# Keeping x resident on chip in a two-layer graph attention kernel, with a shorter adjacency ring

### What does this kernel compute?

```python
def layer_0(h, adj, a):                       # h: 8192 x 64, adj: 8192 x 8192 of 0 and 1 (int32)
    e = h @ a[:D, :] + (h @ a[D:, :]).T
    e = jnp.where(e > 0, e, 0.2 * e)
    attention = softmax(jnp.where(adj > 0, e, -9e15), axis=1)
    return relu(attention @ h)

def layer_1(x, adj, W, a):
    h = x @ W
    e = leaky_relu((h @ a[:F])[:, None] + (h @ a[F:])[None, :], 0.01)
    attention = softmax(jnp.where(adj > 0, e, -1e12), axis=1)
    return elu(attention @ h)

x = layernorm(x + layer_0(x, adj, a0))
x = layernorm(x + layer_1(x, adj, W, a1))
```

### What does the change do?

x gets a buffer of its own, 16 KB a partition, and no longer lies in the ring. The normalised rows x1 of a group are written over the group's x. The buffers `x_res`, `own_x1`, `other_x1` and `sum_group` go, with the eight loads of x that filled the first. The ring has six slots, where it had eight, so a tile's load waits for the tile six before it. The product for u still borrows four slots; the load waits of the first pass and the places of the last pass's masks are fitted to six slots.

```diff
--- before.py
+++ after.py
@@ -58,7 +58,8 @@
 LIFT = 64.0
 EPS = 1e-5
 SLOPES = (0.2, 0.01)
-ADJ_SLOTS, SIGN_SLOTS, PLUS_SLOTS, LOADS = 8, 6, 3, 8
+ADJ_SLOTS, SIGN_SLOTS, PLUS_SLOTS, LOADS = 6, 6, 3, 8
+U_LOAN = 4
 U_SLOTS = 2
 CONSTS = 5 * 16
 WARM_FIRST, WARM_LAST = 24, 36
@@ -84,6 +85,7 @@
 FINAL = FIRST[-1]
 AHEAD = GROUP_STEPS
 COPY = AHEAD - 1
+FREED_FIRST = (GROUPS * BATCHES) % ADJ_SLOTS
 JOINED = LAST[-2] - 1, LAST[-1] - 1
 
 
@@ -130,12 +132,11 @@
         u_rows = sb("u_rows", [P, U_SLOTS + 1, GN])
         u1_row = u_rows[:, U_SLOTS, :]
 
-        free_masks = adj_sb[:, :, :, :].rearrange("p a j i -> p (a j i)")[:, 0:(AHEAD + STEPS1) * SB * GN]\
-            .rearrange("p (t j i) -> p t j i", t=AHEAD + STEPS1, j=SB)
-
-        loans = adj_sb[:, :, :, :].rearrange("p a j i -> p (a j i)").bitcast(FP32)
-        product_u = loans[:, 0:N // 2].rearrange("p (b f) -> p b f", b=BLOCKS)
-        x_sb = loans[:, N // 2:N].rearrange("p (b f) -> p b f", b=BLOCKS)
+        ring_steps = adj_sb[:, :, :, :].rearrange("p a (s j) i -> p (a s) j i", j=SB)
+
+        product_u = adj_sb[:, 0:U_LOAN, :, :].rearrange("p a j i -> p (a j i)").bitcast(FP32)\
+            .rearrange("p (b f) -> p b f", b=BLOCKS)
+        x_sb = sb("x_sb", [P, BLOCKS, F])
 
         product_v = plus_0_flat[:, :].bitcast(FP32)[:, 0:BLOCKS * F]\
             .rearrange("p (b f) -> p b f", b=BLOCKS)
@@ -148,9 +149,6 @@
         elu_exp = stage[:, 1, :, 0:F]
         h_first = stage[:, 0, :, :].rearrange("p b f -> p (b f)")[:, 0:HALF * FP]
         sums_1 = sb("sums_1", [P, 2, GB, FE])
-        x_res = sb("x_res", [P, GB, F])
-        own_x1 = sb("own_x1", [P, GB, F])
-        other_x1 = sb("other_x1", [P, GB, F])
         xt1 = sb("xt1", [P, HALF, P])
         h1 = sb("h1", [P, GB, FE])
         ident = sb("ident", [P, P])
@@ -172,7 +170,6 @@
         vmax_part, vmax, norm_2, norm_root, norm_t, norm_q, v_bound = (columns[:, c:c + 1] for c in range(7))
         vmax_one = sb("vmax_one", [1, 1])
         sum_parts = [sb("sum_part_0", [P, FE]), sb("sum_part_1", [P, FE])]
-        sum_group = sb("sum_group", [P, FE])
         sums = [sb("sum_0", [P, FE]), sb("sum_1", [P, FE])]
         small = sb("small", [P, 6, GB])
         own_alone = sb("own_alone", [P, GB])
@@ -181,7 +178,7 @@
         consts_loaded, a_loaded = sem("consts_loaded"), sem("a_loaded")
         x_loaded = [sem(f"x_loaded{i}") for i in range(len(X_PARTS))]
         adj_loaded = [sem(f"adj_loaded{i}") for i in range(LOADS)]
-        res_loaded, out_sent = sem("res_loaded"), sem("out_sent")
+        out_sent = sem("out_sent")
         own_u_scaled, own_u_spread, own_u_made = sem("own_u_scaled"), sem("own_u_spread"), sem("own_u_made")
         first_products, first_high, first_minus = sem("first_products"), sem("first_high"), sem("first_minus")
         v_products = sem("v_products")
@@ -270,11 +267,15 @@
 
             return FINAL <= t < FINAL + AHEAD
 
+        def free_slot(m):
+
+            return ring_steps[:, (m + FREED_FIRST * JB // SB) % (ADJ_SLOTS * JB // SB), :, :]
+
         def minus_slot(t):
-            return free_masks[:, t - FINAL, :, :] if in_final(t) else minus_sb[:, t % SIGN_SLOTS, :, :]
+            return free_slot(t - FINAL) if in_final(t) else minus_sb[:, t % SIGN_SLOTS, :, :]
 
         def plus_slot(t):
-            return free_masks[:, AHEAD + t - FINAL, :, :] if t >= FINAL else plus_sb[:, t % PLUS_SLOTS, :, :]
+            return free_slot(AHEAD + t - FINAL) if t >= FINAL else plus_sb[:, t % PLUS_SLOTS, :, :]
 
         def lanes(masks):
 
@@ -296,14 +297,9 @@
                 if n >= LOADS:
 
                     pool.wait_ge(adj_loaded[n % LOADS], 16 * (n // LOADS))
-                if n == BATCHES:
+                if n >= BATCHES and n % ADJ_SLOTS == 0 and n < BATCHES + ADJ_SLOTS:
 
                     pool.wait_ge(u_by_node, len(NODE_U))
-                if n == BATCHES + ADJ_SLOTS // 2:
-
-                    pool.wait_ge(products_made, 2 * (GROUPS - 1))
-                    pool.wait_ge(first_products, 1)
-                    pool.wait_ge(sum_in, len(NODE_SUM))
                 if n < BATCHES:
                     to = own_adj[:, n, :, :]
                 else:
@@ -403,12 +399,6 @@
                 rows = slice(half * F, (half + 1) * F)
                 sp.dma_start(w_ext[rows, 0:F], w).then_inc(consts_loaded, 16)
                 sp.dma_start(w_t_sb[:, half, :], w_t).then_inc(consts_loaded, 16)
-
-            for g in range(GROUPS):
-                if g >= 1:
-
-                    sp.wait_ge(rows_ready, g)
-                sp.dma_start(x_res[:, :, :], x_rows[:, of_group(g), :]).then_inc(res_loaded, 16)
             sp.wait_ge(out_ready, 1)
             sp.dma_start(out, num[:, :, 0:F]).then_inc(out_sent, 16)
             sp.wait_ge(out_sent, 16)
@@ -473,10 +463,10 @@
             def transpose(k):
 
                 pe.wait_ge(rows_ready, k + 1)
-                x1 = own_x1 if k == 0 else other_x1
                 for m in range(HALF):
+                    pair = slice(k * GB + 2 * m, k * GB + 2 * m + 2)
                     ins = nc.tensor.transpose(acc[:, OTHER, m * P:(m + 1) * P],
-                                              x1[:, 2 * m:2 * m + 2, :].rearrange("p b f -> p (b f)"), ident[:, :])
+                                              x_sb[:, pair, :].rearrange("p b f -> p (b f)"), ident[:, :])
                 ins.then_inc(xt_made, 1)
 
             def project(k, half):
@@ -574,7 +564,7 @@
                     act.wait_ge(masks_used, t - SIGN_SLOTS + 1)
                 if t == FINAL:
 
-                    act.wait_ge(masks_ready, last_step_of_batch(GROUPS * BATCHES - ADJ_SLOTS + 1) + 1)
+                    act.wait_ge(masks_ready, last_step_of_batch(GROUPS * BATCHES - ADJ_SLOTS + AHEAD * SB // JB - 1) + 1)
                 if s == 0:
                     if kind == "rows":
                         if g == 0:
@@ -778,8 +768,7 @@
 
             def residual(g):
 
-                dve.wait_ge(res_loaded, 16 * (g + 1))
-                link(stt(y, o, 0.0, x_res[:, :, :], ALU.max, ALU.add))
+                link(stt(y, o, 0.0, x_sb[:, of_group(g), :], ALU.max, ALU.add))
 
             def centre(rows, to):
                 link(nc.vector.reduce_sum(small[:, 0, :], rows, AX.X))
@@ -851,8 +840,8 @@
 
             def sum_of_group(k):
 
-                link(nc.vector.reduce_sum(sum_group[:, :], h1[:, :, :].rearrange("p b f -> p f b"), AX.X))
-                ins = tt(sum_parts[1][:, :], sum_parts[1][:, :], sum_group[:, :], ALU.add)
+                link(nc.vector.reduce_sum(sum_parts[0][:, :], h1[:, :, :].rearrange("p b f -> p f b"), AX.X))
+                ins = tt(sum_parts[1][:, :], sum_parts[1][:, :], sum_parts[0][:, :], ALU.add)
                 if k == GROUPS - 1:
                     ins.then_inc(sum_in, 1)
                 else:
@@ -948,7 +937,7 @@
             take_middle(0)
 
             def rows_before(k):
-                return (own_x1 if k == 0 else other_x1)[:, :, :]
+                return x_sb[:, of_group(k), :]
 
             minus_done, plus_done = 1, 1
             for t, (n, kind, g, s) in enumerate(STEPS[:FINAL]):
@@ -1045,8 +1034,9 @@
                         sum_of_group(k)
                     if k == 0 and s == NORMALISE:
 
-                        link(tt(own_x1[:, :, :], own_x1[:, :, :], wide(small[:, 3, :], F), ALU.mult))
-                        link(ts(own_x1[:, :, :], own_x1[:, :, :], -1.0, None, ALU.add))
+                        own_x1 = rows_before(0)
+                        link(tt(own_x1, own_x1, wide(small[:, 3, :], F), ALU.mult))
+                        link(ts(own_x1, own_x1, -1.0, None, ALU.add))
                     if s == PRODUCTS:
                         multiply_plus(k)
                         multiply_minus(k)
@@ -1108,7 +1098,7 @@
             link(nc.vector.reciprocal(small[:, 1, :], num[:, :, F]))
             tt(o, num[:, :, 0:F], wide(small[:, 1, :], F), ALU.mult).then_inc(elu_in, 1)
             dve.wait_ge(elu_in, 1)
-            link(stt(y, o, 0.0, own_x1[:, :, :], ALU.max, ALU.add))
+            link(stt(y, o, 0.0, rows_before(0), ALU.max, ALU.add))
             dve.wait_ge(elu_out, 1)
             link(stt(y, elu_exp, 1.0, y, ALU.min, ALU.add))
             link(centre(y, y))
```

### What did one profiled run look like?

The page is one execution under the profiler, slowest core; times in us unless marked ns, Lnnn a source line. Parts: engine busy times, 40 slices in busy tenths (PEclk is TensorE's granted clock), DMA queues, the critical chain, the costliest instruction groups (busy, mean ns, idle before and its releaser), DMA issues.

```text
span 880.3 us, 21776 instructions; the slowest of 8 cores (873.3 to 880.3 us)
## 1 busy us (share of the span) xinstructions
PE 739.6 (84%) x9419; PEld 705.8 (80%) x9419; DVE 620.4 (70%) x1100; ACT 648.9 (74%) x653; POOL 132.5 (15%) x187
## 2 busy tenths in 40 slices
PE   2687877888797889999888879999879879999883
PEld 0587877888687879898787779999878879999873
DVE  5999656557585567966674567975676467885997
ACT  2786867766766679898676778888678768998640
POOL 4765301000011000100010000110010000010010
PEclk9899999999989999999989999999989999999997
DMA  8999999999999999999999999999999999999000
GB/s 145 77 85 86 85 86 86 94 87 85 85 90 90 86 86 88 85 92 87 87 87 92 87 86 87 87 94 87 87 85 96 87 87 85 87 95 83 11 1 13
DMA packets 21695, 73.10 MB, mean 83 GB/s; under 512 B 3680, under 2 KB 3808, under 8 KB 21472
## 3 DMA queue, kind: packets, MB, share of 16 engines
q0 software_dynamic: 18432, 67.12, 91.2%
q1 hardware_dynamic: 2944, 4.52, 2.2%
q10 hardware_dynamic: 224, 0.07, 0.2%
HBM read 272.76 MB, written 0.26 MB: 310 GB/s over the span
## 4 chain that ended last, share of the span: by engine, by line
DMA 67%; PE 13%; DVE 8%; ACT 8%; issue 3%; POOL 1%; SPq 0%; POOLq 0%; DVEq 0%
DMA adj_sb<-adj_t 62%; PE acc L462 12%; ACT minus_sb L595 7%; DMA own_adj<-adj_t 3%; DVE plus_sb L703 2%; DMA adj_sb<-x_rows 2%; DVE minus_sb L696 1%; POOL stage L255 1%; DVE w_pair L982 1%; DVE plus L882 0%; POOL plus L351 0%; DVE plus L725 0%; DVE stage L745 0%; DVE uv L927 0%; DVE stage L764 0%
## 5 line engine op out<-in xcount | busy, mean ns | idle before, releaser
L595 ACT ACTIVATE minus_sb<-u_rows,uv 128x1024 int8<-128x1024 f32 x512 | 553.0, 1140 | 123.1 <-PE acc L462 113.9
L462 PE MATMUL acc<-plus,plus_sb 128*128 128x195 bf16 x4480 | 440.9, 252 | 104.0 <-DVE plus_sb L703 100.3
L462 PEld LDWEIGHTS acc<-plus,plus_sb 128*128 128x128 fp8e4 x4480 | 385.5, 99 | 131.3 <-issue 124.3
L462 PE MATMUL acc<-minus,minus_sb 128*128 128x130 f16 x4544 | 316.8, 223 | 0.0
L462 PEld LDWEIGHTS acc<-minus,minus_sb 128*128 128x128 fp8e4 x4544 | 290.2, 99 | 0.6
L696 DVE TENSOR_TENSOR minus_sb<-minus_sb,adj_sb 128x1024 int16<-128x1024 int16 x224 | 153.8, 689 | 193.1 <-DMA adj_sb<-adj_t 186.1
L703 DVE TENSOR_TENSOR plus_sb<-adj_sb,minus_sb 128x1024 int16<-128x1024 int16 x224 | 155.3, 695 | 10.1 <-PE acc L462 10.0
L314 POOL DMA_DIRECT2D adj_sb<-adj_t x112 | 59.8, 535 | 618.4 <-DVE plus_sb L703 577.5
L696 DVE TENSOR_TENSOR minus_sb<-minus_sb,own_adj 128x1024 int16<-128x1024 int16 x60 | 45.4, 763 | 17.1 <-DMA own_adj<-adj_t 11.3
L595 ACT ACTIVATE minus_sb<-u_rows,other_uv 128x1024 int8<-128x1024 f32 x48 | 51.3, 1140 | 6.9 <-PE acc L462 6.7
L703 DVE TENSOR_TENSOR plus_sb<-own_adj,minus_sb 128x1024 int16<-128x1024 int16 x56 | 39.2, 700 | 3.9 <-PE acc L462 3.9
(11 more groups left out here) (170 smaller groups left out, 378.5 us busy)
## 6 DMA issues: line engine op xcount, KB each, us to landing
adj_sb<-adj_t POOLq DMA_DIRECT2D x112, 512.0 KB, 41.6
own_adj<-adj_t POOLq DMA_DIRECT2D x16, 512.0 KB, 27.4
x_res<-x_rows SPq DMA_DIRECT2D x8, 256.0 KB, 13.3
adj_sb<-x_rows SPq DMA_DIRECT2D x1, 1024.0 KB, 13.6
adj_sb<-x_rows SPq DMA_DIRECT2D x1, 768.0 KB, 9.4
adj_sb<-x_rows SPq DMA_DIRECT2D x1, 256.0 KB, 7.2
out<-stage SPq DMA_DIRECT2D x1, 256.0 KB, 3.0
a_row<-a_row ACTq DMA_DIRECT2D x1, 64.0 KB, 8.0
```

What stands on the lines that cost most here:

```text
L462: ins = nc.tensor.matmul(acc[:, bank + b // per_bank, place:place + cols], masks[:, j, (block + b) * P:(block + b + 1) * P], parts[:, firs ...
L595: ins = nc.scalar.activation(minus_slot(t)[:, j, :], row, ACT.Sign, bias=v)
```

### What were the times without the change?

| what | value |
|---|---|
| time, median of 3 runs | 883.87 us (883.48 to 884.16) |
| the profiled execution: its time, its span | 882.25 us, 880.3 us |
| spans of the eight cores | 873.3 to 880.3 us |
| TensorE busy | 739.6 us (84%) |
| ScalarE busy | 648.9 us (74%) |
| VectorE busy | 620.4 us (70%) |
| GpSimd busy | 132.5 us (15%) |
| DMA engines: share of the queue of adjacency tiles | 91.2%, 67.12 MB |
| DMA engines: share of SyncE's queue | 2.2%, 4.52 MB |
| chain of waits: transfers into the ring from the adjacency | 62% |
| mean granted clock of TensorE | 0.960 to 0.973 |

### What was predicted before the run?

The prediction took the stream of adjacency tiles to bound the kernel. From 883.9 us it took 7 us for the reloads removed and added 1 us for lost ring depth, giving 877.9 us: 878 us, between 872.5 and 884.5.

### What happened to the run time?

New time over old: 0.9916, so faster.

With the change the kernel takes 877.32 us (median of 8 runs, 874.26 to 880.85) against 884.01 us before (8 runs, 882.55 to 886.95) in the same series. The ratio is 0.9916, 95% interval 0.9893 to 0.9938: 7.4 us faster, between 5.5 and 9.5 us.

A forecast was written before the change was run, and what follows sets the result against it.

The forecast's parts named there:

- What bounds the kernel: Where the change acts, the stream of adjacency tiles bounds the kernel; VectorE stands idle 186 us for them before its minus masks.
- What a reload costs: In the tile stream, each 256 KB reload of x displaces only some 116 KB of adjacency, about 1.3 us at 86 GB/s.
- How many of them count: Eight reloads give 8 to 10 us at most; one near the start and one near the end count less, so 7 us.
- What six slots cost: At the three own-pass gaps the engines should just stay fed; 1 us charged for unevenness among the sixteen.
- How much work is left in a pause: In an own pass no slot comes free for 21.1 us; six slots leave about two tiles in flight, some 10 us.
- The way to the other side: Two tiles in flight do not hold the rate: 4 us lost at each of three gaps, 889 us; chance of slower 0.12.
- The sum: For the whole kernel, 883.9 - 7 + 1 = 877.9 us, predicted as 878 us; chance of faster by over 0.2%: 0.73.

### Why was the prediction right, with the gain put too low?

The main cause of the outcome is the eight reloads of x that the change takes out. They ran on the same DMA engines as the adjacency tiles that bound the kernel. Taking seven of the eight out of the kernel before, with its eight ring slots left as they were (the residual of the other groups then adds the first group's rows), gave 876.6 us against 885.2 us, a ratio of 0.9894. Putting all eight back into the changed kernel gave 886.2 us. The forecast was 878 us (872.5 to 884.5), faster, and the change measured 877.3 us.

- *What bounds the kernel.* The forecast said the stream of adjacency tiles, from VectorE's 186 us of waiting for them. After the change that wait is 177.0 us, and the rate away from own passes and reloads is about 86 GB/s in every kernel run here. Right. The tiles are converted from int32 on the way, so 86 GB/s written are some 344 read by each core. The Trainium skill, "HBM Reference", section "Specifications (TRN2)", states about 358 GB/s of memory for each core when both of a pair stream. The trace agrees with a core near that share, though no run here isolates the memory.
- *What a reload costs.* The forecast read it off the rates: 93 GB/s in a window with a reload and 86 without, so of 256 KB only some 116 KB of adjacency were displaced, 1.3 us of stream. Measured: 1.3 us each when seven are taken out, 1.1 us each when eight are put back. Right. The Trainium skill, "DMA: Bandwidth & Descriptors", section "Issuing engines are not separate DMA queues", says that transfers run on the same DMA engines and interleave whichever engine issued them. The trace agrees, since SyncE's reloads delay GpSimd's tiles though nothing waits for the reloads.
- *How many of them count.* Eight at 1.3 us would have been about 10 us; the forecast entered 7, because one reload falls near the start and one near the end. This is the term that was too small: the seven later reloads alone were worth 9.4 us (7.3 to 11.5; 8.6 by the medians). Putting eight back cost 8.6 us, some 6 to 11 if the two intervals are taken as independent. For the first reload the reason has something to it: it ran at 7.2 us, and from 0 to 20 us the DMA engines were busy only 0.81 of the time. No run takes it out alone. For the last one it is open. With seven gone and eight slots kept, the part of the span behind the third own pass, with one reload, shrank by 0.8 us (126.6 to 125.8). The parts between own passes, with two each, shrank by 3.3 and 2.2 us, but the part ahead of the first own pass shrank by only 0.8 us for two. These are single executions.
- *What six slots cost.* The forecast said 1 us, for engines that just stay fed. Holding the kernel before to six tiles cost 1.1 us (-1.0 to +3.1). The changed kernel with its reloads put back, which has six slots and as many reloads as the kernel before, lies 1.2 us above it (-0.6 to +2.9). And the full change lies 0.22% or 1.9 us above the kernel that keeps eight slots and the first reload, again inside the uncertainty. A cost of 1 to 2 us is likely and not shown by the time. What the traces show is a dip in the DMA share, the mean busy share of the sixteen DMA engines, which reads 1.01 to 1.03 while the stream is unbroken. In the slowest core of the changed kernel it falls at the end of the last two own passes to 0.97 and 0.98 and the rate to 83 and 80 GB/s, with one and two of the eight cores below 1.00. With the reloads and six tiles it is five of eight; with eight slots and one reload no core goes below 1.01.
- *How much work is left in a pause.* In each of the three own passes no slot comes free for 21.7 us from issue to issue. The forecast said that with six slots about two tiles, some 10 us, would still be queued at its end. Right, if the last tile issued ahead of the pause is taken and not the median tile. Over all cores and the three pauses that tile landed 44.5 to 46.4 us after its issue in the kernel before, 31.9 to 34.9 us in the changed kernel, and 18.3 to 21.0 us with loads held to four tiles (the medians of all tiles are 41.6, 29.4 and 16.9 us). That leaves 23 to 25 us of queued work, 10 to 13 us, and with four tiles an empty queue 1 to 3 us before the next tile is asked for; that one then takes 7.8 to 11.4 us to land, and the next slot comes free only about 7.5 us behind it. With 10 us left a dip is not to be expected from the sum alone; the forecast charged its 1 us for unevenness among the sixteen DMA engines, which no run here shows.
- *The way to the other side.* It was 4 us lost at each of the three own passes, 889 us. That needs fewer slots: with loads held to four tiles the changed kernel took 900.2 us, about 7 us more at each.
- *The sum.* The forecast was 7 us gained and 1 us lost, 6 in all; measured were 7.4 us (5.5 to 9.5). The runs say about 9 gained and 1 to 2 lost. That 878 lies within 1 us of the measured median owes something to luck: by the ratio, the 883.9 us that the forecast started from would become 876.5 us.

Nothing else of the diff shows. VectorE's busy time is 621.0 us against 620.4, so writing x1 over x costs it nothing to speak of.

### What carries over to other kernels?

When a stream of transfers sets the time, look first for other bytes on the same DMA engines: here 256 KB cost 1.1 to 1.3 us though nothing waited for them. Their price can be read from the rates: bytes of the small transfer, less the rise of the total rate over the window, divided by the rate of the stream. A ring's depth is not priced by the steady state but by the longest pause in which no slot comes free. Compare that pause with the time from issue to landing of the tile issued last ahead of it, which can be some microseconds above the median. Keep a margin: here 10 us of queued work still went with a dip on some cores, and 23 us did not.

### What did the runs show of the hardware beyond that?

A 256 KB reload displaced less than its own bytes: while one ran, the total written went from 86 to 93 GB/s (to 97 on another core) at the same DMA share of 1.02. So a byte of a converted tile, which is read as four, takes more of the stream than a byte of a plain transfer; whether the reading or the DMA engines set that price, no run separates. The cores of one execution differ in how they pass a pause: in the changed kernel core 1 fell to 80 GB/s at the third own pass and core 7 stayed at 86, though both ran the same program, and their spans were 875.2 and 866.5 us. Why one core's queue runs thinner than another's stays open. The rate can also fall while the engines are fully busy: with eight slots and one reload, core 3 moved 80 GB/s at a share of 1.03 between 420 and 430 us, and 85 to 86 in the 20 us before. No run here separates what slows it; it is why the shares, and not the rates alone, are read as signs of an empty queue.
